# Degrees moved between two message-passing layers, twenty sums as one fp32 product, more fillers, a split last norm

## The chip, the cores and the metric

One core of a Trainium2 chip runs the whole program in one launch. The metric is the device time of an execution in microseconds (us). The profile's engines are TensorE (PE, with its weight loads as PEld), VectorE (DVE), ScalarE (ACT), GpSimd (POOL) and SyncE (SP); GpSimd and SyncE issue most of the transfers.

## What is computed

Two graph layers run one after the other over 1250 nodes of 512 features and 21250 edges, whose targets `dst` are sorted. After each, the node's old value is added and the row normalised.

```python
# layer 0
msg = relu(x[src] + edge_attr_64 @ W_e + b_e)
h = (1 + eps) * x + segment_sum(msg, dst)
y = silu(bn(silu(bn(h @ W1 + b1)) @ W2 + b2))
x = layernorm(x + y)
# layer 1
m = relu(concat(x[src], edge_attr_128) @ V1.T + b1) @ V2.T + b2
agg = segment_sum(m, dst)
x = layernorm(x + bn(gru(agg, x)) + x)
```

In layer 1 the product with V2 is taken after the sum over edges, so its bias b2 has to be multiplied by each node's number of edges, its degree.

## The kernel before

**Edges.** Both layers go through the edges in 167 tiles of 128. Twelve tiles are a group (14 groups) whose targets lie in one window of 128 nodes; four tiles are a chunk; two tiles are a step. For each tile GpSimd gathers 128 rows by `src` into one of 14 slots (`gather`, L452, its DMA at L464), from `x` in layer 0 and in layer 1 from a table of x @ V1h + b1 that the kernel writes to HBM between the layers. For an even tile TensorE makes the edge product (L556) and VectorE adds it to the gathered rows (L1206). For an odd tile ScalarE copies the gathered rows into a PSUM bank (`place`, L949) and TensorE accumulates the edge product on them. ScalarE takes the relu into `msg_hi` (L961), VectorE the remainder into `msg_lo` (`low_message`, L1198), and two fp32r products with a one-hot matrix of targets add both to the window's bank (`sum_product`, L586 and L587). The one-hots are made by VectorE for a chunk at a time (L1192); edge features are split into high and low parts by ScalarE (L926) and VectorE (L1173, its instruction at L1120).

In layer 0 every fourth tile is "whole" (`whole`, L301): the relu goes to `msg_whole` in fp32, there is no low part, and one fp32 product (L584), which the trace shows as two passes, takes the place of the two. `lows` (L305) counts how many tiles of a layer have a low part, and the waits on the semaphore `low` go by it.

**Order.** Each engine has its own loop over the steps, written out by hand (`edges`: L625 for TensorE, L973 for ScalarE, L1256 for VectorE). TensorE sums tiles two steps behind their edge products. When a group is summed, ScalarE copies its bank out, TensorE transposes it (L609) and VectorE adds it to the aggregate (`add_window`, L1209, the instruction at L1221). GpSimd's gathers wait for a low part or a placed tile fourteen tiles back.

**Degrees.** In layer 1 the last tile of each chunk is followed on TensorE by one product per tile of the one-hots with a two-column matrix of ones (`degrees`, L592, L600) into bank 7. `add_window` adds them to `deg_r` (L1227), and TensorE waits for that addition before it starts the next group's degrees. In layer 0 bank 7 holds other things until the sixteenth step. `deg_r` is zeroed by ScalarE between the layers (L1055). It lies in memory that `pre` of the layer 0 network, which runs between the edge layers, also uses.

**Between the layers.** Layer 0's network is a chain of products on TensorE, followed by the first layernorm and the table. Where TensorE would idle, `keep_busy` (L533) issues transposes of an identity whose result nobody uses; L797 issues eight of them after the second block of nodes, ahead of the first transposes of normalised rows (L766).

**The end.** The last recurrent step goes over the nodes in pieces of 512, 384 and 354 for each of four feature blocks. In the very last of these twelve steps VectorE also takes the statistics of the three blocks of nodes before (`last_blocks`, L1505), with a reciprocal root by GpSimd (L486), and ScalarE normalises them (`last_norm`, L1066); the step's own instructions (L1540, L1544, L1547 on VectorE, L1094 and L1100 on ScalarE) wait behind all three on the same queues.

Of the kernel before, what the change touches and what calls it, by code (L numbers as in the profile page):

```python
# [5 lines left out]
F32 = mybir.dt.float32  # L6
# [29 lines left out]
SUM_LAG = 2  # L36

TURN_X = 3


BE_HI, BE_LO, WITH_BE = 64, 96, 97
# [33 lines left out]
def gnn_program(nc, x, src, dst, attr0, attr1, W_e, b_e, W1, W2, V1h, V1e, v_b1, V2, v_b2, Wg, cols, out):  # L75
    with ExitStack() as ctx:
# [4 lines left out]
        def at(name, shape, dt, offset):  # L81
            return nc.alloc_sbuf_tensor_at(name, shape, dt, offset=offset)
# [67 lines left out]
        attr_hi = at("attr_hi", [P, RING, CHUNK * P], F32R, B0 + 32 * KB)  # L150
        attr_lo = at("attr_lo", [P, RING, CHUNK * P], F32R, B0 + 20 * KB)
        msg_hi = [at("msg_hi0", [P, MSG, D], F32R, B0 + 68 * KB), at("msg_hi1", [P, MSG, D], F32R, A0 + 40 * KB)]
        msg_whole = at("msg_whole", [P, MSG, D], F32, B0 + 68 * KB)
        msg_lo = [at("msg_lo0", [P, MSG, D], F32R, B0 + 80 * KB), at("msg_lo1", [P, MSG, D], F32R, B0 + 96 * KB)]
        hot = [at("hot0", [P, HOT, CHUNK, P], F32R, B0 + 92 * KB), at("hot1", [P, HOT, CHUNK, P], F32R, A0 + 34 * KB)]
        sums = [at("sums0", [P, 2, D], F32, B0 + 54 * KB), at("sums1", [P, 2, D], F32, A0 + 52 * KB)]
# [13 lines left out]
        h_hi = at("h_hi", [P, KD, N], F32R, B0)  # L170
        h_lo = at("h_lo", [P, KD, N], F32R, B0 + 20 * KB)
        s_hi = at("s_hi", [P, KH, N], F32R, B0 + 40 * KB)
        s_lo = at("s_lo", [P, KH, N], F32R, B0 + 80 * KB)
        pre = at("pre", [P, 2, N], F32, B0 + 120 * KB)
        y_t = at("y_t", [P, KD, N], F32, B0)


# [122 lines left out]

        def whole(L, t):  # L301

            return L == 0 and t % 4 == 3

        def lows(L, tiles):  # L305

# [15 lines left out]
        def chunk_tiles(c):  # L322

            return range(c * CHUNK, min(TILES, (c + 1) * CHUNK))
# [5 lines left out]
        def pieces(n):  # L330

            w = NODE_CHUNKS[n % 3][1]
            return [(0, w)] if n < 3 * KD - 1 else [(at, min(P, w - at)) for at in range(0, w, P)]

        def feature_major(b):

# [99 lines left out]
        def _(pool):  # L436
# [46 lines left out]
            def rstd(n, slot):  # L483
# [10 lines left out]
            pool.wait_ge(pool_consts, 5)  # L494
            nc.gpsimd.affine_select(out=ident[:, :], in_=ident[:, :], compare_op=ALU.not_equal, fill=1.0, base=0,
                                    pattern=[[-1, P]], channel_multiplier=1).then_inc(pool_consts, 1)
            pool.wait_ge(src_in, 16)
            n = 0
            for L in range(2):
# [23 lines left out]
        def _(pe):  # L523
# [45 lines left out]
            def sum_product(L, t):  # L569

                g, c = t // GROUP, t // CHUNK
                start, stop = t % GROUP == 0, t % GROUP == GROUP - 1 or t == TILES - 1
                if whole(L, t):
                    pe.wait_ge(relued[L], t + 1)
                else:
                    pe.wait_ge(low[L], lows(L, t + 1))
                if t % CHUNK == 0:
                    pe.wait_ge(hot_ready[L], c + 1)
                if start:

                    wait(pe, window_added[L], g - 1)
                acc, h = sum_bank[g % 2], hot[L][:, c % HOT, t % CHUNK, :]
                if whole(L, t):
                    mm = nc.tensor.matmul(acc, h.bitcast(F32), msg_whole[:, t % MSG, :], start=start, stop=stop)  # L584
                else:
                    nc.tensor.matmul(acc, h, msg_hi[L][:, t % MSG, :], start=start, stop=False)  # L586
                    mm = nc.tensor.matmul(acc, h, msg_lo[L][:, t % MSG, :], start=False, stop=stop)  # L587
                if L == 1 and t == chunk_tiles(c).stop - 1:
                    mm = degrees(c)
                mm.then_inc(summed[L], 1)  # L590

            def degrees(c):  # L592

                tiles = chunk_tiles(c)
                g = tiles.start // GROUP
                if tiles.start % GROUP == 0:
                    wait(pe, degree_added, g)
                for t in tiles:
                    stop = t % GROUP == GROUP - 1 or t == TILES - 1
                    mm = nc.tensor.matmul(degree_bank[0:2, 0:P], ones_r[:, :], hot[1][:, c % HOT, t % CHUNK, :],  # L600
                                          start=t % GROUP == 0, stop=stop)
                return mm

# [189 lines left out]
            for t in range(BLOCKS + 3):  # L793
                if t < BLOCKS and not AHEAD <= t < 2 * AHEAD:
                    turn_y(t)
                    if t == AHEAD - 1:
                        keep_busy(8)  # L797
                if t >= 3:
                    table_high(t - 3)
                if 0 <= t - 2 < BLOCKS:  # L800
                    turn_x1(t - 2)
                if AHEAD <= t < 2 * AHEAD:
                    turn_y(t)
                if t >= 3:
                    table_low(t - 3)
# [19 lines left out]
                         X_hi[:, k, :], X_lo[:, k, :]) for k in range(KD)]  # L825


            pe.wait_ge(low[1], TILES)
            pe.wait_ge(wh_split, 1)
            w = NODE_CHUNKS[0][1]  # L830
            product(bank[0][:, 0:w], gate(0, 0, 1, 0), stop=False)
# [82 lines left out]
        def _(act):  # L914
            def copy(to, of):
                return nc.scalar.activation(to, of, ACT.Copy)  # L916
# [35 lines left out]
            def message_high(L, t):  # L952

                if odd(t):
                    act.wait_ge(add_mm[L], t + 1)
                else:
                    act.wait_ge(added[L], t // 2 + 1)

                wait(act, summed[L], t - MSG + 1)
                to = msg_whole if whole(L, t) else msg_hi[L]  # L960
                nc.scalar.activation(to[:, t % MSG, :], edge_bank(t) if odd(t) else rows_of(L, t),  # L961
                                     ACT.Relu).then_inc(relued[L], 1)

# [81 lines left out]
            for b in range(BLOCKS):  # L1045
# [6 lines left out]
                if b >= BLOCKS - 3:  # L1052
                    for k in range(KD)[b - (BLOCKS - 3):][:1 if b < BLOCKS - 1 else None]:
                        copy(agg[1][:, k, :], zero[:, :].broadcast_to([P, N])).then_inc(agg_zero, 1)
            copy(deg_r[:, :], zero[0:2, :].broadcast_to([2, N])).then_inc(agg_zero, 1)  # L1055
            edges(1)
            high_of_sums(1, r_hi)
            n = 0
# [20 lines left out]
            for m in range(KD):  # L1079
                for a, w in NODE_CHUNKS:  # L1080
                    four = bank[4 * (n % 2):4 * (n % 2) + 4]
                    act.wait_ge(gate_mm, 4 * n + 2)
                    if n >= 2:
# [1 line left out]
                        act.wait_ge(gru_done, n - 1)  # L1085
                    nc.scalar.activation(g_r[:, n % 2, 0:w], four[0][:, 0:w], ACT.Sigmoid,
                                         bias=gate_bias[:, m:m + 1]).then_inc(r_done, 1)
                    if n >= 3 * KD - 2:
                        last_norm(blocks_of(n % 3 - 1))

                    act.wait_ge(n_in, n + 1)
                    if n:
                        act.wait_ge(gru_done, n)
                    nc.scalar.activation(g_n[:, 0:w], g_r[:, n % 2, 0:w], ACT.Tanh,  # L1094
                                         bias=vec("b_ih", 2 * KD + m)).then_inc(n_done, 1)
                    act.wait_ge(gate_mm, 4 * n + 4)
                    first = pieces(n)[0][1]
                    for here in (slice(0, first), slice(first, w)):
# [10 lines left out]
        def _(dve):  # L1109
# [99 lines left out]
            def add_window(L, g):  # L1209
# [9 lines left out]
                    dve.wait_ge(window_added[L], g)  # L1219
                here = agg[L][:, :, bass.ds(first_node, P)]  # L1220
                nc.vector.tensor_tensor(here, feature_major(sum_bank[g % 2]), here, ALU.add).then_inc(window_added[L], 1)  # L1221
                if L == 1:
                    if g:
                        dve.wait_ge(degree_added, g)

                    here = deg_r[:, bass.ds(first_node, P)]
                    nc.vector.tensor_tensor(here, degree_bank[0:2, 0:P], here.bitcast(F32), ALU.add).then_inc(degree_added, 1)  # L1227
# [298 lines left out]
            for m in range(KD):  # L1526
                for q, (a, w) in enumerate(NODE_CHUNKS):
# [11 lines left out]
                    hidden = four[1][:, 0:w] if m else h_n0[:, a:a + w]  # L1539
                    link(nc.vector.scalar_tensor_tensor(gr, hidden, vec("b_hh", 2 * KD + m), gr, ALU.add, ALU.mult))  # L1540
                    if n == 3 * KD - 1:
                        last_blocks(blocks_of(q - 1))
                        dve.wait_ge(gate_mm, 4 * n + 3)
                    nc.vector.tensor_tensor(gr, gr, four[2][:, 0:w], ALU.add).then_inc(n_in, 1)  # L1544

                    dve.wait_ge(n_done, n + 1)
                    link(nc.vector.tensor_tensor(gd, gh, gn, ALU.subtract))  # L1547

# [68 lines left out]
```

## Time and profile before

| | us |
|---|---|
| median of 3 runs | 823.29 |
| lowest and highest | 823.1, 823.63 |
| the profiled execution | 822.3 |
| its span, first to last instruction | 820.0 |
| busy: PE, DVE, ACT, POOL | 780.5, 633.9, 457.0, 351.7 |

The share of the span that an engine is busy is 95% for PE, 77% for DVE, 56% for ACT and 43% for POOL. These are averages over stages with different limits: the edges of layer 0 end near 232 us, its network and the table fill the time to 391, the edges of layer 1 end near 615, and the recurrent part and the last norm follow. In a row of the trace the first numbers are the start and the duration in us; "[0.30 <-X]" is idle time of that engine ahead of the instruction and what ended it. Register, branch and DMA-issuing instructions aren't counted as busy, and a busy PE isn't PE at its peak, since products are pipelined. In a row by stretch the engines stand in the order PE, PEld, DVE, ACT, POOL, followed by the granted clock as a share of full speed, the DMA share and GB/s.

### The profile page before, as it was taken

How to read it: one execution, taken by the hardware profiler on the slowest of the kernel's cores; microseconds unless marked ns; L12 is line 12 of the kernel's file. 1: busy time of each engine (PE TensorE's matmuls, PEld its weight loads, DVE VectorE, ACT ScalarE, POOL GpSimd, SP SyncE). 2: the span in 40 equal slices, each digit the busy share in tenths (PEclk: the TensorE clock that was granted, in tenths of full speed). 3: DMA queues.
4: the chain of work that ended last, by engine and by line, in shares of the span. 5: the costliest groups of instructions: out<-in, count | busy, mean ns of one | idle time of the engine just before them, and what ended most of it. 6: DMA issues, size and time to landing. Idle time of an engine off the chain costs nothing.

```text
span 820.0 us, 11463 instructions
## 1 busy us (share of the span) xinstructions
PE 780.5 (95%) x3766; PEld 630.2 (77%) x3766; DVE 633.9 (77%) x1131; ACT 457.0 (56%) x819; POOL 351.7 (43%) x377
## 2 busy tenths in 40 slices
PE   7899999899899999999999999999999999999995
PEld 6566665556579999977687888788767898989895
DVE  7899998899889936297699999999986373626255
ACT  4899988788754413214487778778753121111123
POOL 7777777777600000021777777777720000000011
PEclk9999999999999999999999999999999999999999
DMA  7989777777620050023688888888831220200012
GB/s 201 340 286 284 236 233 223 225 225 229 189 104 1 1 205 1 1 78 125 213 256 309 259 262 259 261 260 261 258 102 39 78 77 1 77 1 1 1 52 74
DMA packets 46028, 128.86 MB, mean 157 GB/s; under 512 B 7593, under 2 KB 7849, under 8 KB 45584
## 3 DMA queue, kind: packets, MB, share of 16 engines
q0 software_dynamic: 26720, 87.58, 34.6%
q1 hardware_dynamic: 18756, 40.08, 14.4%
q8 instruction: 31, 0.51, 0.2%
q10 hardware_dynamic: 492, 0.45, 0.2%
q14 instruction: 29, 0.24, 0.1%
HBM read 122.97 MB, written 5.12 MB: 156 GB/s over the span
## 4 chain that ended last, share of the span: by engine, by line
PE 66%; POOL 14%; issue 7%; DMA 6%; DVE 4%; ACT 2%; POOLq 0%; DVEq 0%; ACTq 0%
PE banks L529 36%; POOL raw L464 14%; PE banks L556 13%; PE banks L586 4%; PE banks L587 4%; DMA raw<-in_x,src_sb 4%; DMA raw<-table_dram,src_sb 2%; PE banks L780 1%; PE banks L788 1%; PE banks L781 1%; PE banks L600 1%; DVE raw L1206 1%; PE banks L609 1%; DVE msg_lo L1198 1%; ACT banks L916 1%
## 5 line engine op out<-in xcount | busy, mean ns | idle before, releaser
L464 POOL DMA_INDIRECT raw<-in_x,src_sb x167 | 169.1, 1012 | 51.9 <-issue 43.9
L464 POOL DMA_INDIRECT raw<-table_dram,src_sb x167 | 160.6, 962 | 63.6 <-issue 35.9
L486 POOL TENSOR_TENSOR moments<-moments,minus_half 128x1 f32<-128x1 f32 x32 | 19.9, 621 | 294.3 <-DVE moments L1341 294.3
L916 ACT ACTIVATE banks<-raw 128x512 f32<-128x512 f32 x166 | 99.0, 597 | 52.0 <-DMA raw<-in_x,src_sb 23.2
L1206 DVE TENSOR_TENSOR raw<-banks,raw 128x512 f32<-128x512 f32 x168 | 114.2, 680 | 15.2 <-PE banks L556 13.8
L961 ACT ACTIVATE msg_hi<-raw 128x512 fp32r<-128x512 f32 x168 | 104.9, 624 | 34.3 <-DVE raw L1206 31.2
L1198 DVE SCALAR_TENSOR_TENSOR msg_lo<-raw,msg_hi 128x512 fp32r<-128x512 f32 x168 | 114.0, 678 | 5.2 <-ACT msg_hi L961 4.7
L586 PE MATMUL banks<-msg_hi,hot 128*128 128x512 f32 x293 | 116.1, 396 | 1.2 <-DVE msg_lo L1198 0.7
L587 PE MATMUL banks<-msg_lo,hot 128*128 128x512 f32 x293 | 114.6, 391 | 0.0
L556 PE MATMUL banks<-We_hi,attr 97*128 97x512 f32 x167 | 87.4, 523 | 15.6 <-ACT banks L916 15.1
L1198 DVE SCALAR_TENSOR_TENSOR msg_lo<-banks,msg_hi 128x512 fp32r<-128x512 f32 x125 | 84.6, 677 | 1.6 <-ACT msg_hi L961 1.4
L556 PE MATMUL banks<-V1e_hi,attr_hi 128*128 128x512 f32 x167 | 70.0, 419 | 3.4 <-ACT banks L916 3.4
L961 ACT ACTIVATE msg_hi<-banks 128x512 fp32r<-128x512 f32 x125 | 72.7, 582 | 0.0
L586 PEld LDWEIGHTS banks<-msg_hi,hot 128*128 128x128 f32 x293 | 55.2, 188 | 17.1 <-DVE msg_lo L1198 4.5
L556 PEld LDWEIGHTS banks<-We_hi,attr 97*128 97x128 f32 x167 | 31.7, 190 | 45.7 <-ACT banks L916 34.0
L556 PE MATMUL banks<-We_lh,attr_hl 128*128 128x512 f32 x167 | 66.6, 399 | 0.0
L556 PE MATMUL banks<-V1e_hi,attr_lo 128*128 128x512 f32 x167 | 66.1, 396 | 0.0
L556 PE MATMUL banks<-V1e_lo,attr_hi 128*128 128x512 f32 x167 | 65.8, 394 | 0.0
L587 PEld LDWEIGHTS banks<-msg_lo,hot 128*128 128x128 f32 x293 | 55.1, 188 | 11.7
L1192 DVE TENSOR_TENSOR hot<-iota_f,in_window 128x512 fp32r<-128x512 f32 x84 | 56.7, 675 | 0.0
L1039 ACT ACTIVATE pre<-banks,col 128x512 f32<-128x512 f32 (+2 forms) x36 | 21.4, 603 | 57.2 <-PE banks L529 45.9
L529 PE MATMUL banks<-m_lo,Wg_hi 128*128 128x512 f32 (+2 forms) x144 | 50.7, 352 | 0.0
(187 smaller groups left out, 1727.9 us busy)
## 6 DMA issues: line engine op xcount, KB each, us to landing
attr_sb<-in_attr SPq DMA_DIRECT2D x42, 256.0 KB, 4.1
attr_sb<-in_attr SPq DMA_DIRECT2D x42, 128.0 KB, 4.0
Wg_raw<-in_Wg SPq DMA_DIRECT2D x3, 1536.0 KB, 6.3
raw<-in_x,src_sb POOLq DMA_INDIRECT x167, 4.0
raw<-table_dram,src_sb POOLq DMA_INDIRECT x167, 4.1
x_in<-in_x SPq DMA_DIRECT2D x5, 512.0 KB, 9.6
rows<-in_x SPq DMA_DIRECT2D x1, 2560.0 KB, 12.1
table_dram<-table_sb SPq DMA_DIRECT2D x9, 256.0 KB, 2.0
```

Of the source, the lines that this page charges most:

```text
L464: pool.indirect_dma_start(rows_of(L, t), None, tables[L], bass.IndirectOffsetOnAxis(ap=src_sb[:, t:t + 1], axis=0)).then_inc(gathered[t % ...
L486: nc.gpsimd.tensor_tensor(moments[:, slot * 4 + 2:slot * 4 + 3], moments[:, slot * 4 + 1:slot * 4 + 2], minus_half[:, 0:1], ALU.pow).then_ ...
L529: mm = nc.tensor.matmul(acc, a, b, start=start and i == 0, stop=stop and i == len(passes) - 1)
L556: mm = nc.tensor.matmul(edge_bank(t), features, W, start=n == 0 and not odd(t), stop=n == len(passes) - 1, skip_group_check=odd(t))
L586: nc.tensor.matmul(acc, h, msg_hi[L][:, t % MSG, :], start=start, stop=False)
L587: mm = nc.tensor.matmul(acc, h, msg_lo[L][:, t % MSG, :], start=False, stop=stop)
L916: return nc.scalar.activation(to, of, ACT.Copy)
L961: nc.scalar.activation(to[:, t % MSG, :], edge_bank(t) if odd(t) else rows_of(L, t), ACT.Relu).then_inc(relued[L], 1)
L1039: nc.scalar.activation(pre[:, c % 2, a:a + w], bank[2 + n % 6][:, 0:w], ACT.Identity, bias=vec("b1", c) if c < KH else vec("b2", c - KH)). ...
L1192: nc.vector.tensor_tensor(hot[L][:, c % HOT, 0:len(tiles), :], nodes, own, ALU.is_equal).then_inc(hot_ready[L], 1)
L1198: nc.vector.scalar_tensor_tensor(msg_lo[L][:, t % MSG, :], edge_bank(t) if odd(t) else rows_of(L, t), 0.0, msg_hi[L][:, t % MSG, :].bitcas ...
L1206: nc.vector.tensor_tensor(rows_of(L, t), edge_bank(t), rows_of(L, t), ALU.add).then_inc(added[L], 1)
```

## The change

Layer 1's tiles 7, 15, ... are summed as one fp32 product, with a buffer of that layer's own. Degrees of groups 3 to 13 are counted in layer 0, those of groups 0 to 2 in layer 1 as before; `deg_r` is zeroed by GpSimd at the start, and two buffers of layer 0's network move so that nothing covers it. L797 issues 18 transposes. In the last step the third of the three blocks is normalised after the step's addition (VectorE) and after its tanh (ScalarE).

```diff
+DEGREES_FROM = 3
+WHOLE = 4, 8
...
-        msg_whole = at("msg_whole", [P, MSG, D], F32, B0 + 68 * KB)
+        msg_whole = [at("msg_whole0", [P, MSG, D], F32, B0 + 68 * KB), at("msg_whole1", [P, MSG, D], F32, A0 + 40 * KB)]
...
-        s_lo = at("s_lo", [P, KH, N], F32R, B0 + 80 * KB)
-        pre = at("pre", [P, 2, N], F32, B0 + 120 * KB)
+        s_lo = at("s_lo", [P, KH, N], F32R, B0 + 40 * KB + 4 * KH * N)
+        pre = at("pre", [P, 2, N], F32, B0 + 40 * KB + 8 * KH * N)
...
-            return L == 0 and t % 4 == 3
+            return t % WHOLE[L] == WHOLE[L] - 1
...
+        def counts_degrees(L, g):
+            return (g >= DEGREES_FROM) == (L == 0)
+        def degrees_ahead(L, g):
+            return g - DEGREES_FROM if L == 0 else GROUPS - DEGREES_FROM + g
...
+            nc.gpsimd.memset(deg_r[:, :].bitcast(F32), 0.0).then_inc(agg_zero, 1)
             pool.wait_ge(src_in, 16)
...
-                if L == 1 and t == chunk_tiles(c).stop - 1:
-                    mm = degrees(c)
+                if counts_degrees(L, g) and t == chunk_tiles(c).stop - 1:
+                    mm = degrees(L, c)
...
                 if tiles.start % GROUP == 0:
-                    wait(pe, degree_added, g)
+                    if L == 0 and g == DEGREES_FROM:
+                        pe.wait_ge(flag_ready, 1)
+                    wait(pe, degree_added, degrees_ahead(L, g))
...
-                        keep_busy(8)
+                        keep_busy(18)
...
-            pe.wait_ge(low[1], TILES)
+            pe.wait_ge(low[1], lows(1, TILES))
...
-            copy(deg_r[:, :], zero[0:2, :].broadcast_to([2, N])).then_inc(agg_zero, 1)
...
-                    if n >= 3 * KD - 2:
+                    if n == 3 * KD - 2:
                         last_norm(blocks_of(n % 3 - 1))
+                    if n == 3 * KD - 1:
+                        last_norm(blocks_of(n % 3 - 1)[:-1])
...
                                          bias=vec("b_ih", 2 * KD + m)).then_inc(n_done, 1)
+                    if n == 3 * KD - 1:
+                        last_norm(blocks_of(n % 3 - 1)[-1:])
...
-                if L == 1:
-                    if g:
-                        dve.wait_ge(degree_added, g)
+                if counts_degrees(L, g):
+                    if L == 0 and g == DEGREES_FROM:
+                        dve.wait_ge(agg_zero, 1)
+                    else:
+                        dve.wait_ge(degree_added, degrees_ahead(L, g))
...
                     if n == 3 * KD - 1:
-                        last_blocks(blocks_of(q - 1))
+                        last_blocks(blocks_of(q - 1)[:-1])
                         dve.wait_ge(gate_mm, 4 * n + 3)
                     nc.vector.tensor_tensor(gr, gr, four[2][:, 0:w], ALU.add).then_inc(n_in, 1)
+                    if n == 3 * KD - 1:
+                        last_blocks(blocks_of(q - 1)[-1:])
```

## Rows read from the trace of the kernel before

**Rows 1.** Busy time by stretch: start:end, length, each engine's busy us, clock, DMA.
```profile
110.00:223.00 113.00, 99.75 (x375) 64.53 (x375) 100.52 (x158) 94.45 (x179) 87.00 (x86) 1.00 0.74 221
344.00:380.00 36.00, 34.21 (x203) 28.65 (x201) 30.79 (x70) 8.75 (x14) 7.65 (x11) 1.00 0.27 91
...
440.00:603.00 163.00, 162.52 (x818) 130.78 (x818) 162.96 (x279) 127.89 (x238) 123.17 (x129) 1.00 0.82 262
```

**Rows 2.** Groups of GpSimd's gathers, then the same line's min/median/max in ns.
```profile
L464 POOL DMA_INDIRECT raw<-in_x,src_sb x167 | 169.1, 1012 | 51.9 <-issue 43.9 <-DVE msg_lo L1198 4.0 <-ACT banks L916 2.7
L464 POOL DMA_INDIRECT raw<-table_dram,src_sb x167 | 160.6, 962 | 63.6 <-issue 35.9 <-DMA table_dram<-table_sb 13.0 <-DVE msg_lo L1198 10.7
...
L464 POOL DMA_INDIRECT raw<-table_dram,src_sb x167: 942/946/1286, 391.0 to 601.2; - x167
```

**Rows 3.** Timeline of VectorE and GpSimd in layer 1, from one window sum on.
```profile
498.10 0.67 DVE L1221 TENSOR_TENSOR agg<-banks,agg 128x512 f32 x1
498.70 0.27 DVE L1227 TENSOR_TENSOR deg_r<-banks,deg_r 2x128 f32 x1
...
499.49 0.67 DVE L1198 SCALAR_TENSOR_TENSOR msg_lo<-raw,msg_hi 128x512 fp32r<-128x512 f32 x1
...
499.84 1.15 POOL L464 DMA_INDIRECT raw<-table_dram,src_sb  x1 [0.30 <-issue]
```

**Rows 4.** Timeline of TensorE in both layers; last, what the degree products (L600) waited for.
```profile
153.93 1.02 PE L584 MATMUL banks<-msg_whole,hot 128*128 128x512 f32 x2
...
155.03 0.39 PE L556 MATMUL banks<-We_lh,attr_hl 128*128 128x512 f32 x1
...
503.35 0.39 PE L587 MATMUL banks<-msg_lo,hot 128*128 128x512 f32 x1
...
503.80 0.39 PE L587 MATMUL banks<-msg_lo,hot 128*128 128x512 f32 x1
...
504.55 0.40 PE L556 MATMUL banks<-V1e_lo,attr_hi 128*128 128x512 f32 x1
...
  DVE deg_r L1227: 2.8, 7
```

**Rows 5.** Timeline: each layer's last gather, and its last window sum.
```profile
221.95 0.95 POOL L464 DMA_INDIRECT raw<-in_x,src_sb  x1 [0.30 <-issue]
...
231.92 0.69 DVE L1221 TENSOR_TENSOR agg<-banks,agg 128x512 f32 x1
...
601.22 0.95 POOL L464 DMA_INDIRECT raw<-table_dram,src_sb  x1 [0.30 <-issue]
...
614.25 0.69 DVE L1221 TENSOR_TENSOR agg<-banks,agg 128x512 f32 x1 [2.45 <-PE banks L609]
```

**Rows 6.** Timeline of VectorE and GpSimd in layer 0.
```profile
198.91 0.69 DVE L1120 TENSOR_TENSOR attr_hl<-attr_sb,attr_hl 64x512 fp32r<-64x512 f32 x1
...
199.16 1.26 POOL L464 DMA_INDIRECT raw<-in_x,src_sb  x1 [0.30 <-DVE msg_lo L1198]
```

**Rows 7.** Timeline of GpSimd at the start.
```profile
1.03 0.09 POOL L490 MEMSET minus_half<- 128x4 f32 x1
...
1.24 0.20 POOL L493 MEMSET ident<- 128x128 f32 x1
...
3.24 1.18 POOL L464 DMA_INDIRECT raw<-in_x,src_sb  x1 [1.34 <-DMA src_sb<-in_src]
```

**Rows 8.** Timeline of TensorE at the fillers ahead of the table.
```profile
348.07 1.04 PE L536 MATMUL banks<-ident 128*128 128x128 f32 x8
...
350.50 0.66 PE L766 MATMUL banks<-ident,rows 128*128 128x128 f32 x4 [1.40 <-DVE rows L1419]
```

**Rows 9.** Timeline of the last recurrent step: GpSimd, VectorE and ScalarE.
```profile
805.89 0.55 POOL L486 TENSOR_TENSOR moments<-moments,minus_half 128x1 f32<-128x1 f32 x1 [0.47 <-DVE moments L1341]
...
807.90 0.52 DVE L1544 TENSOR_TENSOR g_r<-g_r,banks 128x354 f32<-128x354 f32 x1
...
809.59 0.71 ACT L1100 ACTIVATE g_z<-banks,gate_bias 128x128 f32<-128x128 f32 x2 [0.32 <-PE banks L529]
```

More of the change, by code:

```diff
@@ L583, in sum_product @@
                 if whole(L, t):
-                    mm = nc.tensor.matmul(acc, h.bitcast(F32), msg_whole[:, t % MSG, :], start=start, stop=stop)
+                    mm = nc.tensor.matmul(acc, h.bitcast(F32), msg_whole[L][:, t % MSG, :], start=start, stop=stop)
                 else:
@@ L587, in sum_product, with degrees @@
                     mm = nc.tensor.matmul(acc, h, msg_lo[L][:, t % MSG, :], start=False, stop=stop)
-                if L == 1 and t == chunk_tiles(c).stop - 1:
-                    mm = degrees(c)
+                if counts_degrees(L, g) and t == chunk_tiles(c).stop - 1:
+                    mm = degrees(L, c)
                 mm.then_inc(summed[L], 1)
-            def degrees(c):
+            def degrees(L, c):
                 tiles = chunk_tiles(c)
@@ L596, in degrees @@
                 if tiles.start % GROUP == 0:
-                    wait(pe, degree_added, g)
+                    if L == 0 and g == DEGREES_FROM:
+                        pe.wait_ge(flag_ready, 1)
+                    wait(pe, degree_added, degrees_ahead(L, g))
                 for t in tiles:
                     stop = t % GROUP == GROUP - 1 or t == TILES - 1
-                    mm = nc.tensor.matmul(degree_bank[0:2, 0:P], ones_r[:, :], hot[1][:, c % HOT, t % CHUNK, :],
+                    mm = nc.tensor.matmul(degree_bank[0:2, 0:P], ones_r[:, :], hot[L][:, c % HOT, t % CHUNK, :],
                                           start=t % GROUP == 0, stop=stop)
@@ L959, in message_high @@
                 wait(act, summed[L], t - MSG + 1)
-                to = msg_whole if whole(L, t) else msg_hi[L]
+                to = msg_whole[L] if whole(L, t) else msg_hi[L]
                 nc.scalar.activation(to[:, t % MSG, :], edge_bank(t) if odd(t) else rows_of(L, t),
```

## The prediction

> **What bounds the kernel now.** I read the table by stretches first, then the gathers, then single instructions of the two edge layers, since nearly all of the change lies there. In layer 0 (to 223 us) TensorE and VectorE are busy for 88 to 89% of a stretch [rows 1]: neither sets the pace. In layer 1 (440 to 603 us) both read as all but full. But GpSimd belongs beside them. One gather takes 0.946 us in the median and 0.30 us lie ahead of it whatever ends them [rows 2], so 1.25 us is the least for a tile, in both layers, and over a layer no more than that stands ahead of a gather, save the first (63.6 - 13.0 = 50.6 us for 166 gaps). Gathers pace layer 0, and layer 1 has almost nothing to spare over them: 12 tiles of a window need 15.0 us of gathers.
>
> VectorE needs as much. Full-width instructions follow one another in 0.60 us and the addition of the degrees costs another 0.19 (498.70 to 499.49 is 0.79) [rows 3]. A window of layer 1 has six additions, twelve low parts, three feature parts, three one-hots and a window sum: 25 x 0.60 + 0.19 = 15.2 us. TensorE needs less. Two product slots take 0.45 us (503.35 to 503.80) [rows 4], so 60 products take 13.6; the four degree products between 503.80 and 504.55 add 0.75 - 0.45 = 0.3, three times a window; the transposes add at most 0.6. That is 14.5 to 15.1.
>
> The two layers also end differently. From the end of the last gather to the last window sum are 231.92 - 222.90 = 9.0 us in layer 0, but 614.25 - 602.17 = 12.1 in layer 1 [rows 5]. Layer 1 carries some 3 us of work that has fallen behind its gathers, and VectorE, as slow as they are, never makes it good.
>
> **A collision that the sum must hold.** Some gathers last longer. At 199.16 one takes 1.26 us; VectorE's subtraction L1120, which reads two tensors in SBUF, ends at 199.60, and the gather 0.82 us later [rows 6]. At 499.84 one takes 1.15; L1198 from 499.49 ends at 500.16 and the gather 0.83 after it [rows 3]. What VectorE reads from PSUM (L1206, and L1198 of odd tiles) shows no such thing. I take it that a gather which meets such an instruction waits for its end. The price over 0.946 x 167 = 158.0 us: 169.1 - 158.0 = 11.1 us in layer 0, 160.6 - 158.0 = 2.6 in layer 1 [rows 2]. The Trainium skill, "SBUF — State Buffer", section "Who interferes with whom", says that a VectorE instruction with two SBUF inputs contends with a GpSimd instruction that reads SBUF; the trace agrees, with the 0.82 and 0.83 us above. By that rule the change helps little, since all that it takes from VectorE in layer 1 reads PSUM; that becomes a rival below.
>
> **The change, part by part.**
>
> *Layer 1, one tile in eight as one fp32 product.* Twenty tiles (7, 15, ... 159), all odd, lose their low part: 20 x 0.60 = 12 us of VectorE, 0.9 a window. On TensorE two fp32 passes stand for two products: 155.03 - 153.93 is 1.10 us with one more slot of 0.23, so 0.87 against 0.45 [rows 4], or 0.42 more a tile, 0.6 a window.
>
> *Degrees.* 131 of 167 products and 11 of 14 additions go from layer 1 to layer 0. Layer 1 gains 0.9 us of TensorE and 0.2 of VectorE a window from the fourth on. There VectorE comes to 15.2 - 0.9 - 0.2 = 14.1 and TensorE to 14.2 to 14.8. In the first three windows TensorE keeps its degrees: 15.1 to 15.7, so it falls behind by up to 2 us before it gains. Afterwards gathers, at 15.0 or more, set the pace.
>
> Layer 0 pays 0.9 us of TensorE and 0.2 of VectorE a window, beside gathers that take over 15: from 110 to 223 us, 21 chunks x 0.3 = 6 us go on top of 99.8 busy in 113 [rows 1]. Covered, so nothing; without the cover it would be 11 x 0.9 = 10 us. New waits: TensorE waits once for the flag of leftovers, long raised, and at each window's first degree product for the addition before it; behind it stand the next two tiles' edge products, for which ScalarE's messages and VectorE's additions wait. In layer 1 that wait took 2.8 us in seven cases [rows 4], 0.4 each; layer 0's idle time holds it. VectorE's new wait for the zeros ends at the kernel's start. The end is not covered: three last products and the last addition stand between the last sum and ScalarE's copies, 0.25 + 0.2 = 0.45 us more in layer 0 and as much less in layer 1 [rows 3, 4].
>
> *Layer 1's end and gathers.* With VectorE faster than the gathers the lag melts, by some 0.5 us a window. The tail falls to layer 0's 9.0 and, for a third edge product on each of the last two tiles, 0.5: 12.1 - 9.5 = 2.6 us won, between 0 (the lag stays) and 3.1. The degrees' 0.45 comes off too and cancels layer 0's. Collisions may go to nothing (-2.6) or to the rate of layer 0 after 110 us: there 86 gathers took 87.0 us against 81.4, 5.6 too many [rows 1, 2], or 11 for 167, which is +8.5. I take them as unchanged, because layer 1's own row is nearest in its instructions; both ends go into the range.
>
> *Zeroing.* GpSimd fills 2x1250 ahead of the first gather. 128x128 takes 0.20 us and constants 0.1 [rows 7], so about 0.1 us per 128 elements, 1.1 in all. It fits into the 1.34 us in which GpSimd waits for the indices: nothing. Were it twice as slow, +0.9. ScalarE's zeroing ahead of layer 1 costs nothing now and saves nothing: the first gather waits there for the table's transfer [rows 2].
>
> *Fillers.* Eight take 1.04 us from 348.07 [rows 8], so 18 end by 350.4 at 0.13 each. TensorE's next transpose starts at 350.50 behind VectorE's rows. Nothing; the clock granted between 344 and 380 us is the full 2.4 GHz already [rows 1], so no speed is won back. Were they twice as slow, +2.
>
> *Last norm.* The addition at 807.90 no longer waits for the third block's norm. GpSimd has the second block's root at 805.89 + 0.55 = 806.44; allowing 0.2 for the bias behind it, the addition could start at 806.65, 1.2 us earlier. But the third block's norm then stands ahead of the final subtraction on VectorE, and on ScalarE ahead of the gate at 809.59, which waits there for TensorE's last product anyway [rows 9]. I take -0.1; ends -1.2 (all passed on) and +0.4 (the gate pushed back). The moved buffers s_lo and pre change addresses alone.
>
> **The sum.** Layer 0's end +0.45, layer 1's end -0.45 - 2.6, last norm -0.1: -2.7. The profiled execution took 822.3 us (span 820.0), 1.0 below the median of the runs, 823.3. So 819.6 for such an execution, and **820.6 us** for the median. A difference within 0.2% (1.65 us) can't be told from none here.
>
> **Rivals.**
> *Collisions take the gain (slower).* Without 20 PSUM low parts, L1198 and L1120 stand back to back in every fourth step, for 1.2 us in which a gather waits, and VectorE, no longer full, runs in a rhythm set by arrivals as in layer 0 after 110 us. For: that stretch has the same instructions, such pairs twice as often, and 0.065 us lost per gather. Against: in layer 1 the loss is 0.016. At layer 0's rate it is +8.5 - 2.7 = +5.8, 829.1. It decides from +2.7: once layer 1's gathers lose more than 5.3 us in all, the kernel is no faster.
> *The lag stays (no change).* TensorE, at 14.8 against 15.0, hardly catches up after three windows that cost it more. For: its rows lie that near. Against: the least count is 14.2. Then only the 0.1 is left: 823.2.
> *Layer 0 is disturbed.* Its 11.1 us of collisions depend on when VectorE's instructions fall, and 11 additions and longer TensorE steps move them. Half as much again would be +5.5, half gone -5.5: 826 or 815.
> *The change doesn't do what it says*, if layer 1's whole sums waited longer for ScalarE than sums wait for low parts now. But a low part follows the same relu on its tile, so I give this nothing.
>
> **How the numbers follow.** Forecast 0.44; collisions 0.27; lag stays 0.17; layer 0 disturbed 0.12, even in sign. Faster: most of the forecast (0.38), the favourable half of the last (0.06) and a little of the lag case (0.02): 0.46. Slower: three quarters of the collisions (0.2), the other half (0.06) and as little of the lag case: 0.28. Same: the remaining 0.26. The range goes from 815.1 (half of layer 0's collisions gone) to 829.1 (layer 0's rate in layer 1). The forecast's own is 817 to 822.
>
> **What would show it.** Right: layer 1's gathers still total 160 to 162 us, the tail behind the last is 9 to 10 us, VectorE in layer 1 is below 97% busy, and layer 0's gathers end near 223. Wrong: gathers of layer 1 above 163.5 us (collisions); a tail still near 12 (lag); gathers of layer 0 off 169 by over 2; the first gather later than 3.3; the transpose later than 350.5 relative to its rows; the final gate later than TensorE's last product.

## The result and the profile after

The changed kernel takes 831.98 us (median; 829.82 to 835.61), the kernel before beside it 823.2 (817.69 to 823.77): a ratio of 1.0128, 95% interval 1.0103 to 1.0153. It is slower by 1.3%, where a gain of 0.3% was forecast; the time lies outside the range. The profiled execution took 831.19 us with a span of 829.3, 9.3 more than the span before.

The groups of gathers after the change, layer 0 first, and then the minimum, median and maximum of layer 1's in ns:

```profile
L477 POOL DMA_INDIRECT raw<-in_x,src_sb x167 | 170.5, 1021 | 51.0 <-issue 43.0 <-DVE msg_lo L1218 4.3 <-ACT banks L933 3.4
L477 POOL DMA_INDIRECT raw<-table_dram,src_sb x167 | 169.5, 1015 | 63.6 <-issue 41.4 <-DMA table_dram<-table_sb 13.0 <-DVE msg_lo L1218 4.9
...
L477 POOL DMA_INDIRECT raw<-table_dram,src_sb x167: 942/946/1452, 393.7 to 612.9; - x167
```

Against [rows 2] the median gather is the same 946 ns and the idle time ahead of layer 1's gathers the same 63.6 us. But their sum is 169.5 in place of 160.6: the excess over 158.0 went from 2.6 to 11.5 us. Layer 0's sum went from 169.1 to 170.5.

Busy time over the stretches of [rows 1], after the change:

```profile
440.00:603.00 163.00, 157.22 (x672) 118.79 (x670) 150.06 (x246) 121.78 (x227) 125.53 (x124) 1.00 0.80 252
110.00:223.00 113.00, 104.13 (x453) 67.78 (x451) 100.74 (x164) 92.78 (x177) 87.40 (x85) 1.00 0.74 219
```

In layer 1 VectorE (the third pair) fell from 162.96 to 150.06 us of 163 and TensorE (the first) from 162.52 to 157.22. Both have time to spare now, and the layer takes longer.

The timeline of GpSimd and VectorE in layer 1, after:

```profile
535.05 0.68 DVE L1218 SCALAR_TENSOR_TENSOR msg_lo<-raw,msg_hi 128x512 fp32r<-128x512 f32 x1
535.11 1.44 POOL L477 DMA_INDIRECT raw<-table_dram,src_sb  x1 [0.30 <-issue]
535.65 0.68 DVE L1218 SCALAR_TENSOR_TENSOR msg_lo<-banks,msg_hi 128x512 fp32r<-128x512 f32 x1
...
538.05 0.68 DVE L1140 TENSOR_TENSOR attr_lo<-attr_sb,attr_hi 128x512 fp32r<-128x512 f32 x1
538.10 1.45 POOL L477 DMA_INDIRECT raw<-table_dram,src_sb  x1 [0.30 <-issue]
538.73 0.69 DVE L1226 TENSOR_TENSOR raw<-banks,raw 128x512 f32<-128x512 f32 x1
```

The low part of an even tile ends at 535.73 and the gather that met it at 536.55, 0.82 us later; the feature part ends at 538.73, its gather at 539.55, again 0.82. That is the collision of [rows 3, 6]; a gather that meets one is called held below. The longest in layer 1 cost 0.34 us before (1286 ns against 946) and 0.5 now.

The last gather and the last window sum of each layer, after:

```profile
223.31 1.18 POOL L477 DMA_INDIRECT raw<-in_x,src_sb  x1 [0.30 <-issue]
...
234.17 0.69 DVE L1241 TENSOR_TENSOR agg<-banks,agg 128x512 f32 x1 [0.32 <-PE banks L626]
...
393.70 1.08 POOL L477 DMA_INDIRECT raw<-table_dram,src_sb  x1 [13.02 <-DMA table_dram<-table_sb]
...
612.87 0.95 POOL L477 DMA_INDIRECT raw<-table_dram,src_sb  x1 [0.30 <-issue]
...
623.58 0.69 DVE L1241 TENSOR_TENSOR agg<-banks,agg 128x512 f32 x1 [2.27 <-PE banks L626]
```

This gives the account of the 9.3 us against [rows 2, 5]. Layer 0's gathers end 224.49 - 222.90 = 1.6 later, and its tail is 9.7 in place of 9.0: +0.7. From there to the first gather of layer 1 pass 159.5 in place of 159.1: +0.5 with roundings. Layer 1's gathers take 220.1 from first start to last end in place of 211.2: **+8.9**. Its tail is 9.8 in place of 12.1: -2.3. From the last sum to the end the kernels take the same to 0.1. The sum is +9.4, by rounding 0.1 more than the spans differ.

### The profile page after: what moved, and what is told of

Same layout as the page of the kernel before. It is cut to its first block, busy times and chain, and to the rows that moved or that the text cites. A ratio compares the mean times of both kernels' runs of the same rounds, so it can differ in the third digit from the quotient of the medians.

```text
span 829.3 us, 11463 instructions
## 1 busy us (share of the span) xinstructions
PE 791.4 (95%) x3776; PEld 629.6 (76%) x3776; DVE 626.8 (76%) x1111; ACT 455.6 (55%) x818; POOL 363.2 (44%) x378
## 4 chain that ended last, share of the span: by engine, by line
PE 60%; DMA 12%; POOL 8%; issue 8%; DVE 6%; ACT 6%; POOLq 0%; DVEq 0%; ACTq 0%
PE banks L543 35%; PE banks L570 9%; POOL raw L477 8%; DMA raw<-table_dram,src_sb 6%; DMA raw<-in_x,src_sb 5%; PE banks L598 3%; PE banks L600 3%; PE banks L601 3%; DVE msg_lo L1218 2%; ACT banks L933 2%; DVE raw L1226 2%; ACT msg_hi L978 1%; PE banks L797 1%; PE banks L805 1%; PE banks L798 1%
## 5 line engine op out<-in xcount | busy, mean ns | idle before, releaser
L477 POOL DMA_INDIRECT raw<-table_dram,src_sb x167 | 169.5, 1015 | 63.6 <-issue 41.4
L477 POOL DMA_INDIRECT raw<-in_x,src_sb x167 | 170.5, 1021 | 51.0 <-issue 43.0
L600 PE MATMUL banks<-msg_hi,hot 128*128 128x512 f32 x273 | 108.1, 396 | 1.4 <-DVE msg_lo L1218 1.0
L601 PE MATMUL banks<-msg_lo,hot 128*128 128x512 f32 x273 | 106.9, 391 | 0.0
L570 PE MATMUL banks<-We_hi,attr 97*128 97x512 f32 x167 | 76.0, 455 | 10.5 <-ACT banks L933 10.1
L570 PE MATMUL banks<-V1e_hi,attr_hi 128*128 128x512 f32 x167 | 77.0, 461 | 7.7 <-ACT banks L933 7.4
L1218 DVE SCALAR_TENSOR_TENSOR msg_lo<-banks,msg_hi 128x512 fp32r<-128x512 f32 x105 | 71.5, 681 | 1.4 <-ACT msg_hi L978 1.2
L600 PEld LDWEIGHTS banks<-msg_hi,hot 128*128 128x128 f32 x273 | 51.4, 188 | 15.3 <-DVE msg_lo L1218 3.4
L598 PE MATMUL banks<-msg_whole,hot 128*128 128x512 f32 x122 | 62.2, 591 | 0.0
L978 ACT ACTIVATE msg_hi<-banks 128x512 fp32r<-128x512 f32 x105 | 60.9, 580 | 0.0
L601 PEld LDWEIGHTS banks<-msg_lo,hot 128*128 128x128 f32 x273 | 51.3, 188 | 11.3
## 6 DMA issues: line engine op xcount, KB each, us to landing
rows<-in_x SPq DMA_DIRECT2D x1, 2560.0 KB, 12.1
```

What stands on the lines that cost most here:

```text
L477: pool.indirect_dma_start(rows_of(L, t), None, tables[L], bass.IndirectOffsetOnAxis(ap=src_sb[:, t:t + 1], axis=0)).then_inc(gathered[t % ...
L570: mm = nc.tensor.matmul(edge_bank(t), features, W, start=n == 0 and not odd(t), stop=n == len(passes) - 1, skip_group_check=odd(t))
L598: mm = nc.tensor.matmul(acc, h.bitcast(F32), msg_whole[L][:, t % MSG, :], start=start, stop=stop)
L1218: nc.vector.scalar_tensor_tensor(msg_lo[L][:, t % MSG, :], edge_bank(t) if odd(t) else rows_of(L, t), 0.0, msg_hi[L][:, t % MSG, :].bitcas ...
```

## The experiments

**Theory.** What the lag of layer 1 cost at its end it gave back before: a VectorE that is behind runs back to back, gathers run in step with it (at the same pace, so that they meet the same place of its sequence in every window), and few of them meet an instruction with two inputs in SBUF. With 20 low parts less VectorE catches up, the step is lost, and gathers collide as in layer 0. **Rivals**: the fp32 products (TensorE), or the degrees that moved.

**What keeps the step.** It is not a wait for slots: in layer 1 no gather of any kernel below, save the first, has more than 0.32 us of idle time ahead of it, and the sum is 63.6 us in every one. By these rows it is the collision itself. A low part in the kernel before, the gather that it holds, and those of two later windows:

```profile
484.30 0.67 DVE L1198 SCALAR_TENSOR_TENSOR msg_lo<-raw,msg_hi 128x512 fp32r<-128x512 f32 x1
484.65 1.13 POOL L464 DMA_INDIRECT raw<-table_dram,src_sb  x1 [0.30 <-issue]
...
515.05 1.14 POOL L464 DMA_INDIRECT raw<-table_dram,src_sb  x1 [0.30 <-issue]
...
530.25 1.13 POOL L464 DMA_INDIRECT raw<-table_dram,src_sb  x1 [0.30 <-issue]
```

With 499.84 [rows 3] between them, and so from 469 us to the layer's end: the third gather of each window, every 15.2 us, is held by 0.18 to 0.20 us. That is what VectorE's 15.2 us a window are over the 15.0 of twelve gathers. In a4 below, whose VectorE adds no degrees from the fourth window on and needs 15.0, one gather alone is held after 462 us. Before, 14 of layer 1's 167 gathers are more than 0.02 us over the median, after the change 38. Over the fourteen kernels of the table 304 are, and each ends 0.81 to 0.83 us after a VectorE instruction with two inputs in SBUF (0.88 for the first of the layer), which leaves transfers no part in it.

All ratios are to the kernel before, run beside. "Gathers" are the sums of both groups; "VectorE" is its busy time from 440 to 600 us of layer 1; a tail runs from the end of a layer's last gather to the start of its last window sum. One profiled execution stands behind each.

| kernel | ratio, 95% interval | median us | gathers, layer 0 / 1 | VectorE of 160 | tails |
|---|---|---|---|---|---|
| before | 1 | 823.2 | 169.1 / 160.6 | 160.0 | 9.0 / 12.1 |
| after | 1.0128 [1.0103, 1.0153] | 831.98 | 170.5 / 169.5 | 147.1 | 9.7 / 9.8 |
| a4, low parts kept | 0.9996 [0.9974, 1.0018] | 823.84 | 174.1 / 159.5 | 158.8 | 9.6 / 11.7 |
| a5, high parts alone | 1.0073 [1.0047, 1.0099] | 830.39 | 173.9 / 170.6 | 146.8 | 9.1 / 10.4 |
| a1, degrees moved, no whole | 0.9996 [0.9976, 1.0016] | 823.79 | 168.9 / 160.9 | 159.2 | 9.6 / 11.7 |
| a2, whole, degrees not moved | 1.0124 [1.0094, 1.0154] | 833.33 | 166.3 / 174.3 | 145.0 | 9.2 / 12.0 |
| a3, small parts | 0.9987 [0.9963, 1.0011] | 820.81 | 167.1 / 161.9 | 159.1 | 9.2 / 12.1 |
| a6, after, sums in PSUM | 1.0062 [1.0038, 1.0087] | 827.67 | 167.7 / 164.4 | 150.3 | 10.3 / 13.0 |
| b6, before, sums in PSUM | 1.008 [1.0052, 1.0107] | 829.15 | 168.1 / 166.3 | 157.8 | 9.2 / 13.4 |
| c1, a3 without whole in layer 0 | 1.011 [1.0091, 1.013] | 830.7 | 160.4 / 162.0 | 160.0 | 17.0 / 12.1 |
| c2, a1 without whole in layer 0 | 1.0101 [1.008, 1.0122] | 830.48 | 160.3 / 159.8 | 158.7 | 17.4 / 12.9 |
| c3, a3, one in eight in layer 0 | 0.997 [0.9956, 0.9985] | 819.98 | 162.4 / 162.8 | 159.2 | 12.5 / 12.1 |
| d1, whole sums late | 0.9993 [0.9984, 1.0003] | 821.25 | 165.0 / 161.1 | 157.1 | 10.5 / 11.3 |
| d2, the same, degrees not moved | 0.9994 [0.998, 1.0008] | 821.39 | 163.7 / 166.1 | 156.1 | 9.3 / 11.2 |

**VectorE or TensorE: a4 and a5.** a4 gives VectorE its low parts back, with the waits for them, and leaves TensorE's products as changed:

```diff
+        def no_low(L, t):
+            return L == 0 and whole(L, t)
...
-                        if 0 <= t < TILES and not whole(L, t):
+                        if 0 <= t < TILES and not no_low(L, t):
                             low_message(L, t)
```

> Layer 1's twenty whole sums stay one fp32 product each and the degrees stay in layer 0, but VectorE still makes the low part of those tiles, from PSUM, and the sums and slots wait for it as in the kernel before; nobody adds these low parts. Theory (collisions): a gather is held up only when it meets a VectorE instruction with two inputs in SBUF, and a VectorE that is full keeps the gathers in step with itself so that few meet one. VectorE is again at 25 instructions a window (15.0 us), so layer 1's gathers fall back from 169.5 to 160 to 164 us in all, the tail behind the last gather goes back up from 9.8 to 11 to 12, and the kernel comes to 823 to 827 us. Rival (TensorE: the fp32 products with their two passes are what costs): TensorE does the same as in the changed kernel, so the time stays at 830 to 834 and layer 1's gathers stay near 169.

a5 leaves VectorE as changed and makes TensorE lighter than it was before:

```diff
+                if L == 1 and whole(L, t):
+                    mm = nc.tensor.matmul(acc, h, msg_hi[L][:, t % MSG, :], start=start, stop=stop)
```

> Layer 1's twenty tiles are summed as one fp32r product of the high part alone; their low part is left out of the sums. VectorE does what it does in the changed kernel, TensorE saves 20 x (0.87 - 0.23) = 13 us in layer 1 and is lighter than in the kernel before. Theory (collisions): VectorE's rhythm decides, so layer 1's gathers stay at 167 to 171 us in all and the time stays within 3 us of the changed kernel's 832. Rival (TensorE): with TensorE relieved the loss goes, the gathers fall below 163 and the time to 820 to 824.

Layer 1's gathers and the stretch of layer 1 in a4:

```profile
L481 POOL DMA_INDIRECT raw<-table_dram,src_sb x167 | 159.5, 955 | 63.6 <-issue 37.8 <-DMA table_dram<-table_sb 13.0 <-DVE msg_lo L1222 9.7
...
440.00:600.00 160.00, 158.83 (x695) 123.06 (x693) 158.80 (x266) 125.92 (x234) 121.30 (x128) 1.00 0.84 266
```

and in a5:

```profile
L477 POOL DMA_INDIRECT raw<-table_dram,src_sb x167 | 170.6, 1022 | 63.6 <-issue 39.3 <-DMA table_dram<-table_sb 13.0 <-DVE msg_lo L1220 7.6
...
440.00:600.00 160.00, 149.81 (x648) 114.76 (x647) 146.80 (x241) 120.82 (x225) 123.33 (x121) 0.99 0.81 254
```

Twenty low parts that nobody uses win the time of the kernel before back: GpSimd (the fifth pair) gets through 128 instructions in 160 us in place of a5's 121, and layer 1's gathers take 159.5 us in all. The lag is back as well, with a tail of 11.7. So the fp32 products cost nothing that can be told from none while the step is kept. Whether the low parts' work or the waits for them restore it, a4 doesn't tell apart. In a5 TensorE is relieved to 149.81 us, and the gathers still take 170.6: the rival falls as their cause. Of the time, a5 is somewhat nearer to the kernel before than the change is (1.0073 against 1.0128, the intervals just apart), so that a lighter TensorE may give some 4 us back once the step is lost; what of that is the phase of the gathers, a single profile can't tell, the less as this one took 835.57 us, 5.2 above a5's median.

**Whole sums or degrees: a1 and a2.** One half of the change each.

```diff
-WHOLE = 4, 8
+WHOLE = 4, 1000
```

> All of the change but the whole sums of layer 1: each of its tiles has a low part and two products again. Theory (collisions): layer 1's VectorE is at 25 x 0.60 = 15.0 us a window from the fourth window on, as much as the gathers need, so they stay nearly in step: gathers of layer 1 160 to 165 us in all. Layer 0 keeps its 170.5 and its later end (+2.3 us); the tail of layer 1 is 10.5 to 12. Time 823 to 828. Rival (the degrees are what costs, by the work that moved): layer 1's gathers stay near 169 and the time at 830 to 834.

```diff
-DEGREES_FROM = 3
+DEGREES_FROM = 14
```

> All of the change but the move of the degrees: all 14 groups are counted in layer 1, whose tiles 7, 15, ... stay whole. Theory (collisions): VectorE in layer 1 is at 24.1 x 0.60 + 0.19 = 14.6 us a window, less than the gathers, so the step is lost: gathers of layer 1 167 to 171 us. Layer 0 goes back to 169.1 and its end to that of the kernel before. Time 828 to 834. Rival (degrees): gathers of layer 1 fall to 160 to 163 and the time to 821 to 824. Should TensorE with whole sums and degrees (15.1 to 15.7 us a window) set the pace instead, gathers wait for slots and layer 1 ends later still, 832 to 840.

a1 can't be told from the kernel before; a2 has the whole loss, and its gathers of layer 1 took 174.3 us, more than the 167 to 171 expected. a2's tail stays at 12.0 although its VectorE is the least busy of all (145.0); its TensorE, with whole sums and all degrees, is busy for 158.0 of the same 160 us. It lost the step and won nothing at the end.

**The small parts: a3**, with both edits.

> Of the change only the zeroing on GpSimd, the 18 fillers, the split of the last norm and the moved buffers: degrees are all counted in layer 1, which has no whole sums. Every theory: gathers as in the kernel before (169 and 161, save the scatter of layer 0's collisions), tail of layer 1 near 12, and the time within 2 us of the kernel before's median. A loss of more than 2 us would mean that one of the small parts has a price.

No price and no gain that can be told from none. In the seven kernels of the table with VectorE above 158 us of 160, layer 1's gathers sum to 159.5 to 162.8; in the three with 147.1 or less, to 169.5 to 174.3. The four between aren't in order: 157.1 goes with 161.1, but 157.8 with 166.3.

**Without the low parts' SBUF operands: a6 and b6.** VectorE leaves the sum of an even tile in PSUM:

```diff
-                nc.vector.tensor_tensor(rows_of(L, t), edge_bank(t), rows_of(L, t),
+                nc.vector.tensor_tensor(edge_bank(t), edge_bank(t), rows_of(L, t),
```

> The changed kernel, but VectorE adds the gathered rows of an even tile into the PSUM bank of its edge product, and the relu and the low part of even tiles read that bank, as those of odd tiles do; the edge product of the even tile after next waits for the low part and no longer for the addition. Theory (collisions): the low parts of even tiles no longer read two tensors in SBUF, so the delays behind them go (5.2 of 12.5 us in layer 0 and 5.4 of 11.5 in layer 1), those behind the feature parts (3.7 and 5.4) stay: gathers total 163 to 167 in each layer, and the time falls to 819 to 826. Rival (gathers are lengthened by something else, such as the transfers): both totals stay at 168 to 172 and the time at 830 or more. Should the longer hold on the two banks stall TensorE, the totals fall but the time stays above 830 with more time between gathers than 0.30 us.

> The same edit on the kernel before. Theory (collisions): layer 0's gathers go from 169.1 to 163 to 166 us, layer 1's stay at 158 to 161, with its VectorE still full and its tail at 11 to 12; the time falls by 3 to 6 us, to 817 to 821. Rival (something else lengthens gathers): layer 0's total stays within 2 us of 169 and the time does not fall. With TensorE stalled on the two banks the time rises instead.

Both times missed, b6's by its sign, and of the four totals only a6's of layer 1 came as expected. Giving each held gather's excess to the instruction with two inputs in SBUF that ended 0.82 us before the gather did, the low parts of even tiles hold gathers for 6.6 and 6.2 us in the two layers of the changed kernel (the 5.2 and 5.4 of the expectation are too low), and for nothing in a6 and b6. But the one-hots, which held 0.5 and nothing, hold 4.2 and 4.4 us in a6 and 4.2 and 7.6 in b6. GpSimd and VectorE in layer 1 of b6:

```profile
486.92 1.60 POOL L464 DMA_INDIRECT raw<-table_dram,src_sb  x1 [0.30 <-issue]
487.03 0.67 DVE L1193 TENSOR_TENSOR hot<-iota_f,in_window 128x512 fp32r<-128x512 f32 x1
```

They too read two tensors in SBUF, and the gather ends 0.82 us after the one-hots do (487.70 to 488.52). So the mechanism stands, and my reading of its price doesn't: taking one kind of instruction away shifts the rhythm, and gathers meet another. Being nearly full isn't enough either: b6's VectorE is at 157.8, and in nine of its fourteen windows of layer 1 a one-hot holds one gather for 0.63 to 0.68 us, where the kernel before pays 0.19. The tails of layer 1 grew to 13.0 and 13.4 besides; why isn't shown.

**The same trade in layer 0: c1, c2, c3.** If the theory holds, more work for VectorE must shorten layer 0's gathers.

```diff
-WHOLE = 4, 1000
+WHOLE = 1000, 1000
```

> The kernel with the small parts of the change alone, and no whole sums in layer 0 either: its 41 whole tiles get a low part on VectorE and two products, as all tiles of layer 1. That adds 41 x 0.60 = 25 us of work to VectorE in layer 0 and takes 41 x 0.42 = 17 us from TensorE. Theory (collisions; a full VectorE keeps the gathers in step): VectorE comes to 25 x 0.60 = 15.0 us a window in layer 0, as in layer 1, so layer 0's gathers fall from 167 to 169 to 160 to 164 us in all, while the tail behind the last grows from 9.0 to 11 to 13; time 816 to 822, no slower than the kernel before. Rival (each engine's work adds up, gathers are lengthened by chance): layer 0's gathers stay at 166 to 174, VectorE falls behind, and the time rises to 826 or more.

> The same with the degrees of groups 3 to 13 counted in layer 0, as in the change. Theory: layer 0's VectorE is at 15.2 us a window and full, its gathers at 159 to 163 us in all and its tail 11.5 to 13.5; layer 1 without degrees is at 15.0, with gathers at 160 to 164; time 816 to 823. Rival: as above, layer 0's gathers at 166 to 174 and the time 826 or more.

> As the first, but layer 0 keeps every eighth tile whole (the pattern that the change gives to layer 1). Theory: VectorE is at 23.5 x 0.60 = 14.1 us a window in layer 0, short of the gathers' 15.0, so it is not full and the gathers are not kept in step: layer 0's gathers stay at 166 to 172 us and the time at 819 to 826. Rival (more low parts on VectorE lengthen or shorten the gathers in proportion): their total lies half-way between that of one tile in four and that of none.

(c3 has `WHOLE = 8, 1000`.) Layer 0's gathers in c1, then in c3 with the stretch of layer 0:

```profile
L477 POOL DMA_INDIRECT raw<-in_x,src_sb x167 | 160.4, 961 | 57.9 <-issue 25.9 <-DVE msg_lo L1218 25.2 <-ACT banks L933 6.5
```

```profile
L477 POOL DMA_INDIRECT raw<-in_x,src_sb x167 | 162.4, 972 | 50.9 <-issue 45.1 <-ACT banks L933 5.2 <-DMA src_sb<-in_src 0.3
...
110.00:222.00 112.00, 105.47 (x396) 66.49 (x396) 110.56 (x178) 98.41 (x189) 80.69 (x85) 1.00 0.76 225
```

The gathers of c1 and c2 did fall by some 7 us, as expected. Their times did not: 25 us of low parts are more than layer 0 can hold, gathers wait for slots (57.9 in place of 50.9 us idle), and the tail doubles to 17. In c1 VectorE's window takes 15.7 us there, not 15.0, with the same 25 instructions: ahead of a feature part and behind it pass 0.71 and 0.72 us (starts at 164.62, 165.33 and 166.05), not 0.60. So the backlog from the layer's start is never worked off: from the third window to the thirteenth each window's sum comes 22 us behind its last gather. c3's gathers missed the other way: I expected its VectorE to be short of full, but it is busy for 110.56 us of 112 (99.79 in the changed kernel's same stretch, 100.0 before), and the gathers fell to 162.4. Half-way between one in four and none, as the rival had it, is 163.8, nearer than the theory's 166 to 172; d1 and d2, with 107.7 and 108.0 us busy in that stretch and 165.0 and 163.7 us of gathers, lie between as well. In layer 0 the gathers thus shorten gradually as VectorE fills, without a sharp change. c3's layer 0 shows the trade in the small, against a3: gathers 4.7 us less, tail 3.3 more. c3 is the version that beats both kernels: 0.997 of the time before. That one in eight, and not the small parts, makes the difference to a3 (0.9987) is not shown, as the intervals overlap.

**Giving the lag up at the end alone: d1 and d2.** In the last two windows every odd tile is whole:

```diff
+WHOLE = 8, 1000
+LATE = 144, 148
...
-            return t % WHOLE[L] == WHOLE[L] - 1
+            return t % WHOLE[L] == WHOLE[L] - 1 or (t >= LATE[L] and odd(t))
```

> The change with its whole sums placed otherwise: in layer 1 none before tile 148 and then every odd tile (9 of them), in layer 0 every eighth tile and from tile 144 on every odd one (11); degrees counted as in the change. VectorE keeps its lag, and by it the gathers in step, until near the end of each layer, and then sheds 9 x 0.60 = 5.4 us of low parts. Theory (the lag that VectorE has on the gathers is what keeps them in step, so it must be given up only at the end): layer 1's gathers stay at 159 to 164 us in all and its tail falls from 12.4 to 9.5 to 10.5; layer 0's gathers stay at 161 to 165 and its tail falls from 13.2 to 10 to 11; time 814 to 819. Rival (whole sums cost the gathers wherever they stand): layer 1's gathers rise above 165 and the time is 822 or more. If TensorE sets the tails, they stay at 12 to 13 with gathers in step, and the time stays at 819 to 822.

> The same with all degrees counted in layer 1, as in the kernel before: TensorE has 0.9 us a window more to do there and less room for the two passes of the late whole sums. Theory: gathers of layer 1 at 160 to 164 us; its tail falls less, to 10 to 12; time 815 to 820. Rival as in the run beside it: gathers of layer 1 above 165 and 822 or more.

d1's gathers of layer 1 kept their step (161.1), which rules out that whole sums cost gathers wherever they stand. Its tail is 11.3, only 0.4 less than a1's: TensorE is busy for the whole of 40.00 us from 560 to 600, which fits the last case of the expectation, and the time is in that case's range and not in the theory's. That TensorE sets this tail isn't tested by itself; it is as busy in the kernel before. d2's gathers rose to 166.1, against the theory's 160 to 164, while its VectorE fell to 36.58 of 40 us in that stretch. In both runs gathers are held again once VectorE sheds its work: from tile 158 on by 1.9 us in d1, from 157 on by 3.1 in d2. Neither can be told from the kernel before, and neither beats c3.

## Why the prediction was wrong

**The step that failed** is the one on collisions: "I take them as unchanged, because layer 1's own row is nearest in its instructions". The 2.6 us became 11.5. The choice between the two ends went by which instructions there are; what decides is how they fall, and that changed when VectorE was no longer full. Most of the 2.6 us was no price of instructions at all but the 0.19 us a window by which VectorE's 15.2 exceed the gathers' 15.0. The prediction had both halves in hand: it had these two numbers, it wrote that VectorE would drop to 14.1 us a window and that the lag would melt, and it let the gathers keep the rhythm of a VectorE that had not caught up. With that, the forecast counted the gain of one event and not its price. The rival "collisions take the gain" had the place, and in a VectorE that is no longer full the mechanism. Its other half, pairs that stand back to back and hold a gather for 1.2 us, isn't seen: the longest hold in layer 1 is 0.5. That its size came so near, +8.5 there and +8.9 measured, is in part luck, since the same loss of step cost the gathers 13.7 us in a2. What it lacked was the weight: its "against" (layer 1 loses 0.016 us a gather) was a property of the state that the change ends. (Its 5.3 us over 158.0 make 163.3, not the 163.5 of the last paragraph; nothing hangs on it.)

**Steps that held.** The lag melted: the tail came to 9.8 where 9.5 was predicted, VectorE in layer 1 to 150 of 163 us, under the 97%. The gain from the tail, with the degrees' 0.45, is 2.3 instead of 3.05. Layer 0's end cost 0.7 + 0.5 where 0.45 was given; of these the 0.5 recurs in a1, a4 and a5, whose degrees are moved, but 0.35 to 0.4 also in c1, c3 and d2, whose degrees are not, so its cause stays open. Layer 0's gathers moved by 1.4 us in the profiled execution, within the 2 that the prediction named. But that row isn't steady: with one whole tile in four it is 169.1, 166.3 and 167.1 in the three kernels with layer 0 as before, and 170.5, 168.9, 174.1 and 173.9 in the four that count degrees there. Whether the degrees disturb layer 0 by some us stays open; a1, no slower than before, bounds only what they cost there less what they save in layer 1.

**The small terms**, timelines of the start, of TensorE ahead of the table and of the last step, after:

```profile
1.86 1.13 POOL L510 MEMSET deg_r<- 2x1250 f32 x1
3.38 1.18 POOL L477 DMA_INDIRECT raw<-in_x,src_sb  x1 [0.39 <-DMA src_sb<-in_src]
...
350.82 2.13 PE L550 MATMUL banks<-ident 128*128 128x128 f32 x18
353.26 0.66 PE L783 MATMUL banks<-ident,rows 128*128 128x128 f32 x4 [0.31 <-DVE rows L1441]
...
815.22 0.55 POOL L499 TENSOR_TENSOR moments<-moments,minus_half 128x1 f32<-128x1 f32 x1 [0.46 <-DVE moments L1363]
815.87 0.52 DVE L1566 TENSOR_TENSOR g_r<-g_r,banks 128x354 f32<-128x354 f32 x1
...
818.26 0.78 ACT L1090 ACTIVATE fin<-banks,moments 128x512 f32<-128x512 f32 x1 [1.01 <-DVE moments L1532]
818.94 0.70 ACT L1120 ACTIVATE g_z<-banks,gate_bias 128x128 f32<-128x128 f32 x2
```

The zeroing takes 1.13 us (1.1 predicted), and GpSimd still waits 0.39 for the indices. The first gather starts at 3.38, just past the 3.3 that the prediction named as a sign, but it is the indices' transfer that releases it and not the zeroing. The 18 fillers take 2.13, and TensorE still idles 0.31 for VectorE's rows behind them. The addition is early as predicted, but the gate now waits behind the third block's norm on ScalarE, which ends at 819.04, and no longer for TensorE [rows 9]. From the start of the second block's root to the gate pass 809.59 - 805.89 = 3.7 us before and 818.94 - 815.22 = 3.7 after: nothing won.

## What to carry to other kernels

Two streams of nearly the same period can be locked by the very collision between them: here one short hold a window made the gathers as slow as VectorE, and the other collisions stayed away. So before taking work from an engine that is full, ask what its fixed rhythm keeps apart, and price the gain (the lag melts) and the loss (the rhythm goes) as one event. A collision whose price depends on phase has no price per instruction: taking it from the state before the change, or taking one of the colliding instructions away, says little, and the range of such a term belongs on the path that the change makes likely. Where adding useless work to an engine with time to spare brings time back, as in a4, it is order that was lost and not capacity.

## What the runs showed of the hardware

An indirect gather that meets a VectorE instruction with two inputs in SBUF ends 0.82 us after that instruction, whichever it is: the low part, the feature part, the one-hots. One such instruction costs a gather up to 0.69 us (1.64 in c3 against 0.946), two in a row 1.24 (2.18 at 588.13 in d2), and, by how the two streams fall, it comes to 1.5 to 16 us over 167 gathers of one layer. The Trainium skill, "SBUF — State Buffer", section "Who interferes with whom", says that a VectorE instruction with two SBUF inputs contends with a GpSimd instruction that reads SBUF, and the rows agree; it also tells of a probe in which `tensor_copy` seemed to stall DMA and `tensor_tensor` did not. Here the one-hots, a `tensor_tensor`, held the gather at 486.92 up until 488.52, and for these gathers the measurement decides.
